# Load order, chunk-wise first groups, split matmul fill and spread weight tiles in an attention + FFN layer on 8 cores

## The diff under test

- `pool_items`: the first x piece, then k01, fw, the other x pieces; b, v01 and the six first query tiles (`wq0`, one load of 4608 columns into the space of the residual) behind what else has the place -1; the large value weights in four and two pieces.
- `make_plan`: the first 8 groups are issued by chunk of x, a matmul of each group in turn, evictions at the end; the plan runs 40 matmuls ahead before the first pair; the fill of a pair is halved, one half between its `S` and the `V` of the pair before, one behind that `V`, with some more at diagonal pairs.
- group order: query groups alternate with key and value groups, output groups with value groups; the last 8 output tiles of the last block get buffers of their own (`wo3`, in the space of x).

```diff
--- before.py
+++ after.py
@@ -53,25 +53,28 @@
         yield "va", t, ts
 
 
-def tier2(t):
-    for m in range(6, 12):
-        yield "k", t, m
-    for ts in range(4):
-        yield "vc", t, ts
-        yield "vd", t, ts
-
-
 def queries(s, ms):
     for m in ms:
         yield "q", s, m
 
 
 def part01(s):
-    return [*tier01(2 * s), *queries(s, range(6)), *tier01(2 * s + 1)]
-
-
-def part2(s):
-    return [*queries(s, range(6, 12)), *tier2(2 * s), *tier2(2 * s + 1)]
+
+    first = list(tier01(2 * s))
+    if s == 0:
+        return first + list(queries(s, range(6))) + list(tier01(1))
+    k, v = first[:8], first[8:]
+    for n, m in enumerate((2, 3, 4, 5)):
+        v.insert(3 * n + 1, ("q", s, m))
+    return k + v + list(queries(s, range(2))) + list(tier01(2 * s + 1))
+
+
+def part2(s, outs=()):
+    keys = [x for m in range(6, 12) for x in (("q", s, m), ("k", 2 * s, m), ("k", 2 * s + 1, m))]
+    values = [x for t in (2 * s, 2 * s + 1) for ts in range(4) for x in (("vc", t, ts), ("vd", t, ts))]
+    if outs:
+        values = [x for pair in zip(values, outs) for x in pair]
+    return keys + values
 
 
 def outproj(s):
@@ -88,8 +91,8 @@
 
 PRE = part01(0)
 HALVES = [part2(0), part01(1),
-          part2(1) + outproj(0), with_norm(part01(2), 0, 8),
-          part2(2) + outproj(1), with_norm(part01(3), 1, 8),
+          part2(1, outproj(0)), with_norm(part01(2), 0, 8),
+          part2(2, outproj(1)), with_norm(part01(3), 1, 8),
           part2(3), outproj(2) + norm1(2)]
 TAIL = outproj(3)
 GROUPS = PRE + [g for h in HALVES for g in h] + TAIL
@@ -180,8 +183,10 @@
     DIAG0.append(DIAG0[-1] + (PAIRS[_p][3] >= 0))
 
 EXTRA = (40, 40, 24, 40, 24, 40, 24, 0)
+AHEAD = 40
 LAST = 16
 BOUNDARY = 8
+BESIDE = 2
 
 
 def make_plan():
@@ -227,29 +232,53 @@
     seg = [NPRE]
     for h in HALVES:
         seg.append(seg[-1] + len(h))
-    fill_to(cost[NPRE])
+
+    for kc in range(16):
+        for g in range(8):
+            kind, _, m = GROUPS[g]
+            i = kc - {"c0": 2, "c1": 8, "k": 0}[kind]
+            if 0 <= i < (kparts(m) if kind == "k" else gsize(g)):
+                plan.append(("f", g, i))
+    for g in range(8):
+        if GROUPS[g][0] == "k":
+            plan.append(("f", g, kparts(GROUPS[g][2])))
+        plan.append(("e", g, 0))
+    state.update(g=8, i=0, done=cost[8])
+    fill_to(cost[NPRE] + AHEAD)
     for h in range(8):
         mine = [p for p in range(NP) if PAIRS[p][0] // 6 == h]
         target = cost[seg[h + 1]] + EXTRA[h]
-        left = target - state["done"]
-        bound = BOUNDARY * (6 if h < 7 else 5)
-        weight = sum(width(p) for p in mine if p < NP - LAST)
+        busy = [p for p in mine if p < NP - LAST]
+        ndiag = sum(1 for p in busy if PAIRS[p][3] >= 0)
+        nunit = sum(1 for p in busy if PAIRS[p][4])
+        left = target - state["done"] - BOUNDARY * nunit - 2 * BESIDE * ndiag
+        weight = sum(width(p) for p in busy)
         base, acc = state["done"], 0.0
         for p in mine:
             plan.append(("S", p, 0))
             plan.append(("S", p, 1))
+            share = width(p) / weight * left / 2
+            if p < NP - LAST:
+                acc += share
+                if PAIRS[p][3] >= 0:
+                    acc += BESIDE
+
+                if PAIRS[p][4]:
+                    acc += 2
+                fill_to(base + acc)
             if p:
                 plan.append(("V", p - 1, 0))
                 if PAIRS[p - 1][5]:
                     plan.append(("u", PAIRS[p - 1][0], 0))
-            if p >= NP - LAST:
-                if later:
-                    plan.append(later.pop(0)[1:])
-            else:
-                acc += width(p) / weight * (left - bound)
+            if p < NP - LAST:
+                acc += share
+                if PAIRS[p][3] >= 0:
+                    acc += BESIDE
                 if PAIRS[p][4]:
-                    acc += BOUNDARY
+                    acc += BOUNDARY - 2
                 fill_to(base + acc)
+            elif later:
+                plan.append(later.pop(0)[1:])
             if p and PAIRS[p - 1][5]:
                 plan.append(("w", PAIRS[p - 1][0], 0))
         fill_to(target)
@@ -324,6 +353,11 @@
     return out
 
 
+
+WQ_RING = [GROUPS[g] for g in range(NPLAN) if GROUPS[g][0] == "q" and GROUPS[g] not in PRE]
+WO_RING = [("o", s, fm) for s in range(4) for fm in range(16) if s < 3 or fm < 8]
+
+
 def slab_last(t):
     return GIDX["vd", t, 3]
 
@@ -333,35 +367,40 @@
     out = []
 
     def item(what, arg, need, release, lead):
-        at = max(release, need - lead)
+        at = max(release, need - lead, -1)
         assert release < need, (what, arg, need, release)
         out.append((at, need, what, arg))
 
-    for t in range(8):
-        lead = 260 if t < 2 else 400
+    for piece in range(4):
+        item("x", (0, piece), (-5, -2, -1.5, -1)[piece], -1000, 0)
+    item("k01", 0, -4, -1000, 0)
+    item("f", 0, -3, -1000, 0)
+    for t in range(1, 8):
         release = last_pos(slab_last(t - 2)) if t >= 2 else -1000
         need = first_pos(GIDX["c0", t, 0])
         if t % 2:
-            need = min(need, first_pos(GIDX["q", t // 2, 0]))
+            need = min(need, first_pos(GIDX["q", t // 2, 2 if t > 1 else 0]))
         for piece in range(4):
-            item("x", (t, piece), need - 4 + piece, release, lead)
-    item("f", 0, -10, -1000, 0)
-    item("k01", 0, first_pos(GIDX["k", 0, 2]), -1000, 260)
-    item("b", 0, first_pos(GIDX["k", 0, 2]) + 1, -1000, 260)
-    item("v01", 0, first_pos(GIDX["vb", 0, 0]), -1000, 260)
+            item("x", (t, piece), need - 4 + piece, release, 400)
+    item("b", 0, -0.8, -1000, 0)
+    item("v01", 0, -0.7, -1000, 0)
+    item("wq0", 0, -0.6, -1000, 0)
     for m in range(6, 12):
-        item("k2", m, first_pos(GIDX["k", 0, m]), -1000, 200)
-    item("vc", 0, first_pos(GIDX["vc", 0, 0]), -1000, 200)
-    item("vd", 0, first_pos(GIDX["vd", 0, 0]), -1000, 200)
-    qs = [("q", s, m) for s in range(4) for m in range(12)]
-    for n, q in enumerate(qs):
-        item("wq", n, first_pos(GIDX[q]), last_pos(GIDX[qs[n - 2]]) if n >= 2 else -1000, 200)
-    for n in range(64):
-        g = GIDX["o", n // 16, n % 16]
-        item("wo", n, first_pos(g), last_pos(GIDX["o", (n - 2) // 16, (n - 2) % 16]) if n >= 2 else -1000, 100)
+        item("k2", m, first_pos(GIDX["k", 0, m]), -1000, 150)
+    for n in range(4):
+        item("vc", n, POS["f", GIDX["vc", 0, 0], 4 * n], -1000, 180)
+    for n in range(2):
+        item("vd", n, POS["f", GIDX["vd", 0, 0], 8 * n], -1000, 180)
+    for n, q in enumerate(WQ_RING):
+        item("wq", n, first_pos(GIDX[q]), last_pos(GIDX[WQ_RING[n - 2]]) if n >= 2 else -1000, 200)
+    for n, o in enumerate(WO_RING):
+        item("wo", n, first_pos(GIDX[o]), last_pos(GIDX[WO_RING[n - 2]]) if n >= 2 else -1000, 100)
+    for fm in range(8, 16):
+        item("wo3", fm, first_pos(GIDX["o", 3, fm]), last_pos(slab_last(7)), 400)
     for s in range(4):
         for q in range(4):
-            item("xo", (s, q), first_pos(GIDX["o", s, 4 * q]), POS["n", s - 1, q] if s else -1000, 200)
+            item("xo", (s, q), first_pos(GIDX["o", s, 4 * q]),
+                 POS["n", s - 1, q] if s else last_pos(GIDX["q", 0, 5]), 200)
     for i in range(4):
         item("ffn", i, len(PLAN) + i, last_pos(GIDX["vd", 7, 3]), 300)
     out.sort(key=lambda x: (x[0], x[1]))
@@ -404,6 +443,8 @@
     r_ = [A(61696 + 512 * i, 512) for i in range(16)]
     r_all = A(61696, 8192)
     ob_o = 69888
+    wq0 = A(61696, 4608)
+    wo3 = [A(x_o + 3072 + 1536 * i, 1536) for i in range(8)]
     wor = [A(79104 + 1536 * i, 1536) for i in range(2)]
     qr = [A(82176 + 2048 * i, 2048) for i in range(2)]
     es = [A(86272 + 2048 * i, 2048) for i in range(2)]
...
@@ -590,22 +632,32 @@
                               bv1 if lo else bv0, start=False, stop=True)
         elif kind in ("vc", "vd"):
             cols = 512 if kind == "vc" else 256
-            once(seen, t, vc_in if kind == "vc" else vd_in, 16)
+            once(seen, t, vc_in[i // 4] if kind == "vc" else vd_in[i // 8], 16)
             once(seen, t, x_in[a % 2][i // 4], 16 * (a // 2 + 1))
             mm = t.matmul(bank(FBANK[g], cols=cols), xch(a, i, 128 * b, 128),
                           (wvc if kind == "vc" else wvd)[:, i * cols:(i + 1) * cols],
                           start=first, stop=last)
         elif kind == "q":
-            k = 12 * a + b
-            once(seen, t, wq_in[k % 2], 16 * (k // 2 + 1))
             for slab in range(2):
                 once(seen, t, x_in[slab][i // 4], 16 * (a + 1))
-            mm = t.matmul(o, qr[k % 2][:, i * 128:(i + 1) * 128], xown(i), start=first, stop=last)
+            if GROUPS[g] in WQ_RING:
+                k = WQ_RING.index(GROUPS[g])
+                once(seen, t, wq_in[k % 2], 16 * (k // 2 + 1))
+                w = qr[k % 2][:, i * 128:(i + 1) * 128]
+            else:
+                once(seen, t, wq0_in, 16)
```

(39 more changed lines are left out.)

## The computation

```python
# x: (4, 4096, 2048); widths in: 256, 768, 1024; out of the heads: 256, 512, 768
Q = x @ W_Q; K = x @ W_K; V = x @ W_V      # block upper triangular weights
for tier in range(3):                      # 4, 8, 12 heads of 64
    if tier < 2:                           # low rank 8 per head, from the higher tiers' input
        K += (h_hi @ Fk) @ Pk ; V += (h_hi @ Fv) @ Pv
    out[tier] = softmax(causal(Q K^T / 8)) V
x = layernorm(x + concat(out) @ W_O)
h = silu(x @ w_gate) * (x @ w_up)          # 2048 -> 8192
h = keep_2_largest_of_each_4(h)            # by magnitude
x = layernorm(x + h @ w_down)
```

## Where the time went without the edit

| | |
|---|---|
| time, median of 3 runs | 4749.89 us (4612.95 to 5260.22) |
| profiled execution | 4636.7 us |
| its span (core 0, the slowest) | 4635.2 us |
| spans of the 8 cores | 4589.2 to 4635.2 us |
| granted clock of the cores | 0.967 to 0.973 |
| TensorE busy | 4168.0 us, 90% |
| ScalarE busy | 1233.5 us, 27% |
| VectorE busy | 974.9 us, 21% |
| share of the chain of waits: TensorE, DMA, issue | 81%, 9%, 4% |
| read from HBM | 636.26 MB |

### Its profile

The page is one execution under the profiler, slowest core; times in us unless marked ns, Lnnn a source line. Parts: engine busy times, 40 slices in busy tenths (PEclk is TensorE's granted clock), DMA queues, the critical chain, the costliest instruction groups (busy, mean ns, idle before and its releaser), DMA issues.

```text
span 4635.2 us, 52570 instructions; the slowest of 8 cores (4589.2 to 4635.2 us)
## 1 busy us (share of the span) xinstructions
PE 4168.0 (90%) x19877; PEld 1820.7 (39%) x20272; DVE 974.9 (21%) x1622; ACT 1233.5 (27%) x1399; POOL 294.7 (6%) x560
## 2 busy tenths in 40 slices
PE   4587877897789887799999999999999999999996
PEld 1243332342233322344444444444444444444443
DVE  1123214211311112232222221000122222220001
ACT  0123425553667677111111110000321111110001
POOL 1000000000000000000000000000000000000000
PEclk9799989998999999999999999999999999999998
DMA  7645454455462344444444444445554444444444
GB/s 122 115 103 125 103 97 112 104 118 99 113 132 83 110 108 106 65 91 78 77 75 77 78 78 70 76 75 112 131 96 76 75 77 78 78 70 76 75 76 114
DMA packets 203126, 431.25 MB, mean 93 GB/s; under 512 B 67072, under 2 KB 111232, under 8 KB 201344
## 3 DMA queue, kind: packets, MB, share of 16 engines
q0 software_dynamic: 80064, 271.42, 35.2%
q1 hardware_dynamic: 122816, 156.44, 11.8%
HBM read 636.26 MB, written 62.91 MB: 151 GB/s over the span
## 4 chain that ended last, share of the span: by engine, by line
PE 81%; DMA 9%; issue 4%; ACT 3%; DVE 2%; POOL 0%; DVEq 0%; ACTq 0%; another core or an unknown queue 0%; SPq 0%; POOLq 0%
PE ps L687 38%; PE ps L703 19%; PE ps L656 7%; PE ps L635 4%; PE ps L570 4%; PE ps L595 3%; DMA ar<-wo 3%; DMA ar<-wq 3%; PE ps L603 2%; PE ps L608 2%; ACT ar L922 2%; DMA kspill<-ar 2%; DMA ar<-fw 1%; PE ps L584 1%; DVE ar L757 1%
## 5 line engine op out<-in xcount | busy, mean ns | idle before, releaser
L687 PE MATMUL ps<-ar 128*128 128x512 bf16 x8029 | 1761.7, 379 | 12.5 <-DVE ar L789 2.1
L687 PEld LDWEIGHTS ps<-ar 128*128 128x128 bf16 x8192 | 801.8, 98 | 972.0 <-issue 6.9
L922 ACT ACTIVATE ar<-ps 128x1024 bf16<-128x1024 f32 (+1 forms) x864 | 798.4, 974 | 786.1 <-PE ps L635 784.7
L703 PE MATMUL ps<-ar 128*128 128x512 bf16 x4010 | 881.6, 379 | 7.9 <-DVE ar L827 3.4
L703 PEld LDWEIGHTS ps<-ar 128*128 128x128 bf16 x4096 | 400.0, 98 | 483.3 <-issue 4.3
L656 PE MATMUL ps<-ar 128*128 128x512 bf16 (+3 forms) x1853 | 443.6, 361 | 110.4 <-DVE ar L757 99.2
L827 DVE TENSOR_TENSOR ar<-ar,ps 128x1024 bf16<-128x1024 bf16 x128 | 156.3, 1221 | 1260.2 <-PE ps L687 1260.2
L964 ACT ACTIVATE ar<-ar 128x1024 bf16<-128x1024 bf16 x128 | 135.2, 1057 | 1062.1 <-DVE ar L877 1019.3
L635 PE MATMUL ps<-ar 64*128 64x512 bf16 (+3 forms) x1920 | 284.1, 362 | 58.4 <-ACT ar L922 28.2
L656 PEld LDWEIGHTS ps<-ar 128*128 128x128 bf16 x1920 | 149.5, 99 | 356.9 <-issue 273.5
L968 ACT ACTIVATE ar<-ps 128x512 bf16<-128x512 f32 x64 | 33.1, 602 | 856.1 <-PE ps L703 856.1
(11 more groups left out here) (79 smaller groups left out, 1498.7 us busy)
## 6 DMA issues: line engine op xcount, KB each, us to landing
ar<-wg POOLq DMA_DIRECT2D x128, 512.0 KB, 5.1
ar<-wu POOLq DMA_DIRECT2D x128, 512.0 KB, 5.0
ar<-wd POOLq DMA_DIRECT2D x128, 512.0 KB, 5.0
ar<-vspill SPq DMA_DIRECT2D x24, 768.0 KB, 6.8
ar<-xs POOLq DMA_DIRECT2D x32, 512.0 KB, 12.8
ar<-vspill SPq DMA_DIRECT2D x24, 576.0 KB, 5.9
kspill<-ar SPq DMA_DIRECT2D x96, 128.0 KB, 2.3
vspill<-ar SPq DMA_DIRECT2D x64, 192.0 KB, 2.3
```

The costliest lines, as they stand in the source:

```text
L687: mm = t.matmul(bank(bb + 2 * gu + th), ring[i % 4][:, kc * 128:(kc + 1) * 128], A(x1off(blk) + kc * 1024 + th * 512, 512), start=(kc == 0 ...
L703: mm = t.matmul(bank(tt), A(hoff(blk, 4 * q16 + r) + tt * 128, 128), ring[i % 4][:, r * 512:(r + 1) * 512], start=(q16 == 0 and r == 0), s ...
L922: a.activation(es[x % 2][:, c0:c0 + w * n].rearrange("p (b n) -> p b n", b=w), ps[:, 512 * b0:512 * (b0 + w)].rearrange("p (b n) -> p b n" ...
```

## On the chip

Change in run time: -3.8%.

The changed kernel is faster: ratio to the kernel before 0.9622, 95% interval 0.9599 to 0.9645, so 3.8% less. The medians are 4,666.8 us (4431.07 to 5090.05, 4 runs) against 4,971.13 us (4612.95 to 5260.22, 4 runs). 3.8% of 4,612.95 us, the fastest execution of the kernel before, is about 174 us.

The account below looks back on a forecast made before the run. The prediction took TensorE, idle some 410 us, to limit the part before the untouched FFN; 15 start + 45 query + 65 output + 75 mask + 50 clock - 20 new waits = 230 us, from 4,637 to 4,407; predicted 4,400, range 4,310 to 4,500 us.

Parts of the forecast that it names:

- Faster by over 2%: Whole kernel: the outcome given chance 0.93, against 0.05 for within 2% and 0.02 for slower.
- from 4,637 to 4,407 us: Whole kernel: the sum 15 + 45 + 65 + 75 + 50 - 20 = 230 us, taken off the start time.
- some 410 us: Projections, attention and output projection, first 2,050 of 4,635 us: TensorE limits but idles for about this long.
- 65 us less: Output projection: 88.5 us of weight waits shrink by this, through interleaving with value groups and loading the last block's ahead.
- most of these 74 us and some in the attention: 50 us: Output and query projection matmuls, 0.301 and 0.278 us against 0.219 in the dense FFN: denser work returns 50 us.
- 45 us less: Query projection: of 60.0 us of weight waits, from six tiles in one early load and others alternating with key groups.
- 75 us less: Attention value step: of 99.2 us of mask multiply waits, with half the fill between the scores and that step.
- only the work moved into that wait, 15 us: Start: 22 low-rank and 42 key matmuls run while x lands; loads then limit, so only 15 us is gained.
- take 20 us back: First part of the kernel: new waits on ScalarE, evictions and late loads cost 20 us of the gain.
- The way to no gain: Attention and start: later value steps free exponential buffers later, ScalarE starves, early loads come late; time stays near 4,620 us.

Follow-up runs that it names:

- the kernel with small tiles: Changed kernel with group order undone and each streamed query or output tile after its ring's first two cut to 256 columns, that computation left out; ratio to before 0.9713.

## Afterwards

### Why the prediction was right or wrong

The main cause of the measured 3.8% is the new group order, which spreads the streamed query and output weight tiles between groups whose weights are resident. With the order alone undone the kernel's ratio to before rose from 0.9622 to 0.987, 114 us (128.3 us by the profiled spans): 87.2 us of waits for tiles, and 40.8 us of matmul busy time at a lower clock. Second is the split of the fill (the projection matmuls issued between the attention's steps) around the value step: with it alone undone the kernel took 54 us more by ratio (69.9 us by span), with 69.6 us of mask waits. The start is third, 14 us by ratio (37.7 us by span), and by ratio not clear of noise.

Point by point:

- **"Faster by over 2%", at 4,400 us in 4,310 to 4,500 us.** The direction was right. The measured median, 4,666.8 us, lies outside the range. The step that failed is the base of the sum, "from 4,637 to 4,407 us": 4,637 us is the time of one execution near the fast end, while three executions of the kernel before had taken 4,612.95 to 5,260.22 us, with a median of 4,749.89 us, and the range was stated without regard to that spread. That median times the forecast 0.950 would have been about 4,514 us, and with the measured ratio 4,570 us, so the range had to be wider and higher. The rest of the way to 4,666.8 us comes from how four times between 4,431.07 and 5,090.05 us happened to fall; no step of the sum bears on it. Like for like, the executions that the ratio compares took 4,431.07 and 4,437.86 us, 31 to 38 us above the point forecast and inside the range.
- **The size: 230 us, 5.0%, forecast; 3.8%, about 174 us, measured** (202.2 us between the spans of the two cores compared, 189.5 us in the mean of the six cores of each execution whose traces are complete). The forecast was too large by about a third, mostly through two terms, the output weights and the clock. The "some 410 us" of idle time that it set out from were read on the core that lacks records; core 1 has 386.6 us of it in its first 1,938 us.
- **Waits for output weight tiles, forecast "65 us less": 32.6 us (85.2 to 52.6) on the two cores compared, 40.3 us (84.4 to 44.1) in the mean of six.** This is one mis-sized term. I took it as if all blocks were spread. The trace after has 27.7 us of these waits left in the third block of queries, whose output groups still stand back to back among the last pairs, 8.3 and 7.9 us in the two blocks that are spread, and 8.7 us in the last. The 8.3 us is one wait: a slab of x, four loads of 512 KB, was issued just ahead of the tile in the same queue, and the tile took 18.45 us to land.
- **Clock, forecast as denser work that returns "most of these 74 us and some in the attention: 50 us": 40.5 us of busy time on the two cores compared, 25.8 us in the mean of six.** This is the other mis-sized term, about half of what was forecast, and for a reason that the sentence did not name. I set it down to denser work at large; it came with the tile waits. With the split alone undone TensorE was idle for 61.2 us more and its matmuls 8.7 us longer busy (5.1 us in the mean of six); with the order alone undone it was idle for 87.5 us more and 40.8 us longer busy (35.2 us). With the split alone put into the kernel before, 73.6 us of mask waits went and busy time stayed (4,203.9 and 4,202.8 us). The Trainium skill, "TensorE: Matmul & The Clock Gate", "What's actually happening", says that the throttled state is the default and that activity releases it; the trace of the kernel before agrees, as a burst of six output matmuls behind a wait of 3.62 us ran at a granted clock of 0.50. The runs show besides that the kind of pause matters, not only the sum. The 74 us were read on a core that lacks records, 13 of the 544 output matmuls among them: 159.8 / 531 is 0.301, while core 1 gives 162.2 / 544 = 0.298, so little hung on it. The dense FFN figure beside it, 0.219 us, has the same fault: with all records it is 1770.1 / 8192 = 0.216 us.
- **Waits for query weight tiles, forecast "45 us less": 57.0 us** (59.5 to 2.5 us). Right in kind, too small.
- **Waits of the value step for the mask multiply, forecast "75 us less": 67.4 us** (95.0 to 27.6 us), and 69.6 us came back with the split alone undone. Right. But the term stands only in company: put into the kernel before by itself, the split removed 73.6 us of mask waits and the one comparable execution was 27 us faster, as waits for tiles, spilled values, ScalarE and evictions took half.
- **Start, forecast as "only the work moved into that wait, 15 us".** The waits for the first loads fell by 20.1 us (54.5 to 34.4 us), and with the new start undone the kernel took 14 us more by ratio, 37.7 us by span. That fits 15 us but does not settle the size. The reason, that loads are the limit there, was tested: with the small b and the value and query weights put ahead of slab 1 the ratio was 0.9616, no change. What the sum did not have is that the stores of the first keys queue with the same loads, 12.09 and 9.00 us.
- **New waits on ScalarE, evictions and late loads, forecast "take 20 us back": about 24 us**: 6.8 us more on ScalarE (27.3 to 34.1), 14 us more on evictions in front of the projections (27 to 41), 3 us in the layernorm squares (7.1 to 10.1). Near.
- **The way to no gain, "ScalarE starves and the early loads arrive behind slab 1".** The first half did not happen: the waits for ScalarE grew by 6.8 us only. The second did, with b landing at 45.1 us, but it cost 12.3 us of wait, and putting b ahead of slab 1 changed nothing.

### What to carry to other kernels

In these kernels the load of a tile that is streamed through two buffers can only be issued when a buffer comes free, so where the groups that read such tiles stand back to back TensorE waits for the landing. Put groups with resident weights between such groups before making transfers smaller: spreading them left 55.1 us of 142.3 us of tile waits, cutting the transfers to 64 KB left 75.6 us. The Trainium skill, "DMA: Bandwidth & Descriptors", "Rules for kernel authors", advises to issue a DMA early, do compute, and wait on its semaphore late. The runs agree: with the order alone undone, 87.2 us of tile waits came back.

Price a removed wait in company: the same split of matmuls around a masked step was worth 27 us alone (one execution) and 54 us with the tiles spread. Before a forecast, look at the spread of the times that it starts from, and count the records of the core that it reads; another core of the same execution may have them all.

### What the runs showed of the hardware

The granted clock did not follow the sum of idle time but its kind. Undoing the split brought back 69.6 us of mask waits (82 waits and 97.2 us in all, about 1.2 us each), and busy time rose by 8.7 us, no more than cores differ by. Undoing the order brought back 87.2 us of tile waits (43 waits and 142.3 us in all, about 3.3 us each, up to 13.1 us), and it rose by 40.8 us. The two kinds differ in length and in what stands between them, and no run separates the two. A single wait of 60.3 us, before the first matmul, cost no busy time. The last output block of the kernel before shows the tile waits one by one (chain of waits of core 0):

```profile
1853.81 3.62 DMA ar<-wo
...
1857.67 2.73 PE ps L608 x6
...
1860.93 3.36 DMA ar<-wo
...
1864.43 2.73 PE ps L608 x6
```

Behind waits of 3.62 and 3.36 us each burst of 6 matmuls takes 2.73 us, 0.455 us each, at a granted clock of 0.50, the lower level (1.2 GHz), against 0.216 us (1771.3 / 8192) in the dense FFN at a granted clock of 0.99, the upper one (2.4 GHz). Core 0 lacks records elsewhere, but the changed kernel, on a core with all of them, shows the same bursts of 6 in 2.73 us in its last output block. So in this stretch each such wait costs its own time and, by estimate from these rows, another 6 x (0.455 - 0.216) = 1.4 us in the matmuls behind it.

A streamed tile of 64 KB took 3.3 to 3.6 us (median) from issue to landing in the kernel with small tiles and one of 192 KB 4.0 us in the one with whole tiles, so most of such a load's time does not depend on its bytes. What else is under way can matter more: the eight 64 KB output tiles of the changed kernel took 10.7 us. The Trainium skill, "DMA: Bandwidth & Descriptors", "Anatomy of one DMA — SWDGE (gpsimd) path", puts the fixed part at about 2.0 us. The times here lie above it, with other transfers under way.
